# Gated scan: third tile weighed on VectorE and its cells summed by output products; first mixer's angle chain on GpSimd

### What is the reference?

```python
x = x + delta_rule_attention(layernorm(x))        # first mixer, 4 heads
x = x + window_transformer(layernorm(x))          # depth 2
x = x + state_space(...)                          # needs exp, cos, sin of a few columns:
    dt = exp(log_dt); Lam_r = -exp(log_Lam_real)
    mag = exp(Lam_r * dt); cos(Lam_imag * dt); sin(Lam_imag * dt)
...
# gated scan, 8 heads of 16 channels
gates = softmax(gate_logits, axis=-1)             # (T, 8, 16, 17)
a0, A = gates[..., 0], gates[..., 1:]
u = a0 * v
state = 0
for t in range(T):
    state = A[t] @ state + u[t]                   # ys[t] = state
x = x + ys.reshape(T, 128) @ W_out.T
...                                               # routed feedforward, twice in all
```

### What was edited?

Tile 2 of the scan is weighed by VectorE, right after its `select`, in place of GpSimd. Its `states` step is gone; instead TensorE makes 17 products of the cells (a stride of 17 elements in the weights) with `gwo`, summed in PSUM. The angle chain goes from VectorE to GpSimd, all of it after the step `off.4 3` and before `o_norm 0`; where one VectorE instruction did a multiply and an add with a scalar, GpSimd has two instructions, so 63 steps in place of 55. The eight products of the rotary table stay on VectorE.

```diff
@@ Delta.in_order
-                    next(beside, None)
+                    if once_after is None:
+                        next(beside, None)
+                    elif step == once_after:
+                        for _ in beside:
+                            pass
@@ Delta.vector
-                    "o_var": o_var, "o": o, "add": lambda j: o(j, DELTA_H - 1)}, state_angles(eng))
+                    "o_var": o_var, "o": o, "add": lambda j: o(j, DELTA_H - 1)}, scaled_turns(eng))
@@ Delta.pool
-                self.in_order(eng, base, DELTA_ORDER["pool"], {"norm": norm, "clear": clear, "off": off, "o_norm": o_norm})
+                self.in_order(eng, base, DELTA_ORDER["pool"], {"norm": norm, "clear": clear, "off": off, "o_norm": o_norm}, state_angles(eng), "off.4 3")
@@ SCAN_ORDER, "vector"
-                "... step 27, select 2, row 28, step 28, ... step 30, row 31, add 0, add 1, select 3, weigh 3, states 2, states 3, add 2, add 3",
+                "... step 27, select 2, weigh 2, row 28, step 28, ... step 30, row 31, add 0, add 1, select 3, weigh 3, states 3, add 2, add 3",
@@ SCAN_ORDER, "pool"
-                "... copied 25, copied 26, copied 27, weigh 2",
+                "... copied 25, copied 26, copied 27",
@@ Scan.tensor
                 for j in range(TILES):
-                    done("states", j)
+                    if j == SUMMED_BY_PRODUCTS:          # 2
+                        done("weighed", vector_weighed.index(j))
+                        cells = g_prefix[:, blocks_of(j)].rearrange("p b t c -> p (b t) c")
+                        for c in range(CELL):
+                            ins = eng.matmul(P[:, j, T * j:T * j + T], cells[:, :, c], gwo[:, :], start=c == 0, stop=c == CELL - 1)
+                        ins.then_inc(signals["out"], 1)
+                        continue
+                    done("states", min(j, TILES - 2))
                     eng.matmul(P[:, j, T * j:T * j + T], statesT[:, T * j:T * j + T], gwo[:, :], start=True, stop=True).then_inc(signals["out"], 1)
@@ state_angles, exp (likewise at its two other such places)
-                    step(eng.scalar_tensor_tensor(out=b, in0=a, scalar=part, in1=b, op0=ALU.mult, op1=ALU.add))
+                    step(eng.tensor_scalar(c, a, part, None, ALU.mult))
+                    yield
+                    ready()
+                    step(eng.tensor_tensor(b, b, c, ALU.add))
@@ the eight table products, split off
+        def scaled_turns(eng):
+            for _ in range(TURNS_FROM):                  # 60
+                yield
             eng.wait_ge(loaded["tables"], total["tables"])
             for l in range(DEPTH):
                 for j in range(TILES):
                     ins = eng.tensor_tensor(turnt[:, l, j, :, :], turnt[:, l, j, :, :], qk_scale[:, l, :, :], ALU.mult)
```

More of the change, by code:

```diff
@@ L328, in hybrid_layers, with in_order @@
             counts = delta_counts
-            def in_order(self, eng, base, order, steps_, beside=iter(())):
+            def in_order(self, eng, base, order, steps_, beside=iter(()), once_after=None):
                 eng.wait_ge(slot_free, base + SLOTS)
@@ L1754, in hybrid_layers @@
                 "turned 26, states 0, turned 27, turned 28, turned 29, step 16, row 17, step 17, row 18, step 18, row 19, step 19, row 20, step 20, row 21, step 21, "
-                "row 22, step 22, row 23, step 23, row 24, step 24, row 25, step 25, row 26, step 26, row 27, step 27, select 2, row 28, step 28, row 29, step 29, row "
-                "30, step 30, row 31, add 0, add 1, select 3, weigh 3, states 2, states 3, add 2, add 3",
+                "row 22, step 22, row 23, step 23, row 24, step 24, row 25, step 25, row 26, step 26, row 27, step 27, select 2, weigh 2, row 28, step 28, row 29, step 29, row "
+                "30, step 30, row 31, add 0, add 1, select 3, weigh 3, states 3, add 2, add 3",
             "pool": "scaled 0, scaled 1, scaled 2, scaled 3, input 0, input 1, input 2, scaled 4, scaled 5, input 3, scaled 6, copied 0, input 4, scaled 7, copied 1, input "
@@ L1768, in hybrid_layers @@
         pool_weighed = [int(step.split()[1]) for step in SCAN_ORDER["pool"].split(", ") if step.startswith("weigh")]
+        SUMMED_BY_PRODUCTS = 2
         vector_weighed = [int(step.split()[1]) for step in SCAN_ORDER["vector"].split(", ") if step.startswith("weigh")]
@@ L1780, in hybrid_layers @@
                 | {"prefix_product": TURNS * PRODUCTS_OF_TURN, "prefix_copied": TURNS * (LATER - 1)} \
-                | {k: TILES for k in ("projected", "last_kept", "ends_kept", "start_halved", "start_chosen", "states", "out")} \
+                | {k: TILES for k in ("projected", "last_kept", "ends_kept", "start_halved", "start_chosen", "out")} | {"states": TILES - 1} \
                 | {"row_turned": BLOCKS - 1, "block_ended": BLOCKS - 1, "cleared": 2, "weighed_pool": len(pool_weighed), "weighed": len(vector_weighed)}
@@ L2041, in table_steps @@
             return step, ready
-        table_step, ANGLE_STEPS = [0], 55
+        table_step, ANGLE_STEPS, TURNS_FROM = [0], 63, 60
         def state_angles(eng):
@@ L2086, in state_angles @@
             yield from exp(sm[:, 0:2], sp_[:, 0:2], sm[:, 2:4], sm[:, 4:6], sm[:, 6:8], 2)
-            step(eng.scalar_tensor_tensor(out=sm[:, 8:9], in0=sm[:, 0:1], scalar=-1.0, in1=sm[:, 1:2], op0=ALU.mult, op1=ALU.mult))
+            step(eng.tensor_tensor(sm[:, 8:9], sm[:, 0:1], sm[:, 1:2], ALU.mult))
+            yield
+            ready()
+            step(eng.tensor_scalar(sm[:, 8:9], sm[:, 8:9], -1.0, None, ALU.mult))
             yield
@@ L2112, in state_angles @@
                 ready()
-                step(eng.scalar_tensor_tensor(out=sm[:, 10:11], in0=sm[:, 11:12], scalar=float(-part), in1=sm[:, 10:11], op0=ALU.mult, op1=ALU.add))
+                step(eng.tensor_scalar(sm[:, 14:15], sm[:, 11:12], float(-part), None, ALU.mult))
+                yield
+                ready()
+                step(eng.tensor_tensor(sm[:, 10:11], sm[:, 10:11], sm[:, 14:15], ALU.add))
             yield
@@ L2121, in state_angles @@
             ready()
-            step(eng.tensor_tensor(sm[:, 13:14], sm[:, 14:15], sm[:, 12:13], ALU.min))
+            step(eng.tensor_scalar(sm[:, 13:14], sm[:, 14:15], sm[:, 12:13], None, ALU.min))
             yield
@@ L2125, in state_angles @@
             eng.tensor_scalar(sm[:, 13:14], sm[:, 13:14], float(np.pi / 2), None, ALU.add).then_inc(theta_ready, 1)
-            yield
+            assert table_step[0] == ANGLE_STEPS, table_step
+        def scaled_turns(eng):
+            for _ in range(TURNS_FROM):
+                yield
             eng.wait_ge(loaded["tables"], total["tables"])
-            assert table_step[0] == ANGLE_STEPS, table_step
             for l in range(DEPTH):
```

### Where does the old version spend its time?

How to read it: one execution, slowest core, us unless ns; L and a number is a source line. 1 busy time by engine, 2 the same in 40 slices (tenths; PEclk the granted TensorE clock), 3 DMA queues, 4 the chain that set the end, 5 groups by cost and what they waited for, 6 DMA issues and landing times.

```text
span 683.2 us, 19989 instructions; the slowest of 8 cores (679.9 to 683.2 us)
## 1 busy us (share of the span) xinstructions
PE 472.7 (69%) x8188; PEld 350.3 (51%) x8188; DVE 507.0 (74%) x1440; ACT 328.9 (48%) x914; POOL 225.3 (33%) x325
## 2 busy tenths in 40 slices
PE   3799565887579576787778679984248659983144
PEld 1587233763468233565457435662148559972114
DVE  4896799669967359866987777866866973686786
ACT  1632466557644146665666277872332662321114
POOL 4921496029961156003420200001112462263110
PEclk9999888999789678799889988996667755555566
DMA  7007200000000000000000000000000000000000
GB/s 196 2 4 228 92 1 1 2 1 1 0 2 1 0 1 1 1 1 2 1 1 2 0 1 2 2 2 0 0 0 1 1 3 1 0 0 0 0 0 16
DMA packets 4688, 9.81 MB, mean 14 GB/s; under 512 B 786, under 2 KB 2580, under 8 KB 4500
## 3 DMA queue, kind: packets, MB, share of 16 engines
q1 hardware_dynamic: 4628, 9.04, 4.8%
HBM read 8.78 MB, written 0.26 MB: 13 GB/s over the span
## 4 chain that ended last, share of the span: by engine, by line
PE 37%; DVE 36%; POOL 11%; issue 7%; ACT 7%; DMA 1%; DVEq 0%; SPq 0%; POOLq 0%; ACTq 0%
PE P L1977 6%; PE P L1472 3%; PE P L1033 3%; DVE bound L1600 2%; PE P L1001 2%; PE P L529 2%; DVE arena L1597 2%; PE P L991 2%; PE P L1008 2%; DVE small L727 2%; PE P L1488 2%; PE P L1691 1%; DVE arena L690 1%; DVE arena L691 1%; DVE small L696 1%
## 5 line engine op out<-in xcount | busy, mean ns | idle before, releaser
L1977 PE MATMUL P<-turnt,wqkv 32*32 32x17 f32 x3840 | 58.8, 210 | 0.0
L1977 PEld LDWEIGHTS P<-turnt,wqkv 32*32 32x32 f32 x3840 | 57.9, 152 | 0.0
L860 ACT ACTIVATE arena<-P,small 128x128 f32<-128x128 f32 x128 | 45.1, 382 | 17.4 <-DVE small L727 17.2
L928 POOL TENSOR_TENSOR small<-small,minus_half 128x1 f32<-128x1 f32 x16 | 8.8, 553 | 113.0 <-DVE small L754 112.6
L237 POOL TENSOR_TENSOR small<-small,minus_half 128x4 f32<-128x4 f32 x7 | 7.1, 1016 | 115.3 <-DVE small L1103 107.0
L1829 DVE STREAM_TRANSPOSE wqkv<-arena 128x512 f32<-128x512 f32 x30 | 20.7, 701 | 21.1 <-PE P L1977 20.9
L1402 ACT ACTIVATE arena<-P,small 128x128 f32<-128x128 f32 (+3 forms) x64 | 30.2, 525 | 12.4 <-DVE small L1329 12.1
L1904 ACT ACTIVATE turnt<-P 128x136 f32<-128x136 f32 x56 | 15.5, 282 | 37.5 <-PE P L1977 33.6
L953 PE MATMUL P<-wqkv,feedT 128*128 128x512 f32 x32 | 23.0, 808 | 13.2 <-ACT arena L853 7.8
L1960 PE MATMUL P<-feedT,gwa 128*128 128x128 f32 x136 | 23.0, 344 | 10.0 <-DVE arena L1813 9.4
L860 ACT ACTIVATION_READ_ACCUMULATOR arena<-P,small 128x1 f32 x128 | 28.4, 222 | 0.0
(11 more groups left out here) (352 smaller groups left out, 1504.8 us busy)
## 6 DMA issues: line engine op xcount, KB each, us to landing
wqkv<-in_L_ffn_wqkv SPq DMA_DIRECT2D x1, 1536.0 KB, 9.2
gwa<-in_gates_a SPq DMA_DIRECT2D x1, 1088.0 KB, 11.7
turnt<-in_rope SPq DMA_DIRECT2D x2, 512.0 KB, 10.3
w<-in_L_ffn_w SPq DMA_DIRECT2D x1, 682.0 KB, 12.4
fw<-in_routed_w SPq DMA_DIRECT2D x2, 320.0 KB
bf_tables<-in_bf_tables SPq DMA_DIRECT2D x1, 544.0 KB, 8.4
wwo<-in_window_wo SPq DMA_DIRECT2D x1, 512.0 KB, 10.6
masks<-in_masks SPq DMA_DIRECT2D x1, 384.0 KB, 5.3
```

What stands on the lines that cost most here:

```text
L860: ins = eng.activation(two("p", b, 1024)[:, KEYS * h:KEYS * h + KEYS], bank(0, 4 + 2 * b + h // 4)[:, KEYS * (h % 4):KEYS * (h % 4) + KEYS ...
L1977: ins = eng.matmul(bank_[rows, b], ring_gates[rows, k, TILE_BLOCKS * a + b], ring_factor[rows, k, TILE_BLOCKS * a + b], start=False, stop= ...
```

### How fast was the old version?

| | |
|---|---|
| median of 3 runs | 687.36 us (686.9 to 687.51) |
| profiled execution, its own time | 685.01 us |
| its span, slowest core | 683.2 us |
| spans of the 8 cores | 679.9 to 683.2 us |
| TensorE busy | 472.7 us (69%) |
| VectorE busy | 507.0 us (74%) |
| ScalarE busy | 328.9 us (48%) |
| GpSimd busy | 225.3 us (33%) |

### What happened to the run time?

Run time went down by 1.1%.

The kernel after the change takes 679.38 us (median of 4 runs, 678.72 to 680.36) against 687.13 us (median of 4, 685.91 to 687.51) for the kernel before in the same comparison. The ratio is 0.9891 with a 95% interval of 0.9874 to 0.9909, so 6.3 to 8.7 us less, 7.5 us at its middle. The profiled execution has a span of 676.9 us on its slowest core in place of 683.2 us. In some executions of these kernels the cores of one die show a lower granted clock and take some per cent longer; the ratios leave these executions out, the medians in microseconds do not.

What follows compares the result with a forecast made beforehand. It took VectorE to bound the scan's tail and the first mixer from 24.3 to 37.5 us, TensorE the mixer afterwards. 687.4 - 3.0 (tail) - 1.5 (mixer) = 682.9 us, range 680.0 to 686.2.

Steps and rivals of the forecast that it cites:

- both mechanisms: Scan's tail, net saving 2.6 to 3.5 us, taken as 3.0; first mixer without the small VectorE operations, 1.5 us.
- GpSimd's multiply did not run beside VectorE: Scan's tail: a step takes 4.33 us during the third tile's multiply; on VectorE that multiply needs 2.42, saving about 1.7.
- the reduction taken from VectorE: Scan's tail: one of two reductions, 2.37 of 4.74 us, leaves VectorE; with the moved multiply 4.1 us at most.
- The failed step: Scan's tail: products end near 637.5 us, last reduction near 636.0, so the last product waits up to 1.5 us.
- 0.26 us on each of the 34 instructions: 17 products in the scan's tail: four instructions take 1.20 us, one adds about 0.26, 34 about 8.8 us.
- the sum: Whole kernel: 687.4 less 3.0 for the scan's tail and 1.5 for the first mixer, 682.9 us.
- the small operations in the first mixer: Some 50 pipelined VectorE operations, about 0.1 us each, mostly hidden after 37.5 us when TensorE is full; saving 1.5 us.
- the chain takes some 20 us on GpSimd: First mixer: 62 operations at about 0.3 us fit GpSimd's idle 26.70 us, so following norms should not be late.
- The way to slower: Strided products at 0.8 us end the tail 2 us later; GpSimd operations at 0.5 delay the mixer 1.5: 691 us.

### Why the prediction missed

The main cause of the gain is the scan's tail: with that part of the change alone the kernel took 681.89 us in place of 686.46 us, 4.4 us less by the ratio, and the scan is 4.2 to 4.4 us shorter in the traces. The angle chain gives the rest: alone it took 2.2 us off by the ratio, with the mixer ending 2.0 us earlier on the median core. The prediction had both mechanisms, 3.0 and 1.5 us, and came to 682.9 us with a low end of 680.0 us; 679.38 us was measured.

- That GpSimd's multiply did not run beside VectorE, and moving it would save about 1.7 us: right. Done alone it made the scan 1.73 us shorter.
- That the reduction taken from VectorE is worth 2.37 us at most: right as a term. The failed step is the one behind it, that the last product waits up to 1.5 us for the 17 products, with a net saving for the tail taken as 3.0 us. The prediction put 0.26 us on each of the 34 instructions, 8.8 us; they took 7.81 us, 0.23 us each, and ended 0.34 us after the last reduction. The 0.26 us came from four instructions in 1.20 us, and that stretch holds the start of the first one. In the same trace two such instructions by themselves take 0.79 us, so two more add 0.41 us; by that pace 34 are some 7.4 us (an estimate).
- What the sum did not have: the last product is quicker than before, as it runs directly behind the 17 products and at a higher clock. Windows of the kernel after, around them:

```profile
621.00:627.00 6.00, 0.00 (x0) 0.00 (x0) 5.17 (x21) 0.41 (x1) 0.00 (x0) 0.50 0.00 0
627.00:631.00 4.00, 3.97 (x18) 3.97 (x18) 3.44 (x14) 0.41 (x1) 0.00 (x0) 0.50 0.01 2
631.00:635.00 4.00, 4.00 (x20) 3.88 (x19) 3.58 (x3) 0.00 (x0) 0.00 (x0) 0.90 0.00 0
635.00:641.00 6.00, 0.57 (x3) 0.50 (x2) 4.20 (x26) 1.78 (x9) 1.26 (x2) 0.80 0.00 0
```

and of the kernel before, in the same part of its tail, with its last product from the timeline:

```profile
637.00:641.00 4.00, 1.59 (x4) 1.00 (x4) 3.31 (x4) 0.00 (x0) 0.00 (x0) 0.50 0.00 0
641.00:647.00 6.00, 0.58 (x2) 0.50 (x2) 4.06 (x25) 1.93 (x9) 1.40 (x2) 0.50 0.00 0
```

```profile
640.13 0.79 PE L1986 MATMUL P<-gwo,statesT 128*128 128x128 f32 x2 [1.53 <-DVE statesT L1861]
```

  Before, TensorE was idle but for one product and at 1.2 GHz (0.50) up to the last product, which took 0.79 us and was done 0.84 us behind the last reduction. After, the products run without a break from 627.0 us, the granted clock is 0.50 until 631 us and 0.90 in the mean of the next 4 us, and the last product takes 0.39 us and is done 0.57 us behind the last reduction. So where the prediction took off up to 1.5 us, 0.3 us were gained. Not all of this is the clock. At 0.50 a second product directly behind another one added 0.41 us; after the change the last product is done 0.23 us behind the 17. By these rows some 0.2 us are due to the clock and the rest to its place directly behind the others (an estimate). The tail's sum is then 1.7 + 2.4 + 0.3, some 4.4 us; 4.2 us are measured with the scan's part alone, 4.4 us in the whole change. In all three kernels with the products the last stage is also shorter, 38.75 to 38.91 us against 39.20 to 39.34 us in the four without them. That this 0.4 us comes from the clock was not tested by itself.
- That the small operations in the first mixer cost about 0.1 us each and are mostly hidden once TensorE is full, 1.5 us in all: right in kind, too small. In the 13 us where VectorE is full their removal gave 2.0 us (13.04 to 11.02 us between the first and the last `W`, a VectorE step that each tile has once). Two operations there took 0.57 and 0.63 us, not 0.1, while GpSimd was at work:

```profile
30.22 0.63 DVE L2087 SCALAR_TENSOR_TENSOR sm<-sm 128x1 f32<-128x1 f32 x1
...
36.14 0.57 DVE L2062 SCALAR_TENSOR_TENSOR sm<-sm 128x1 f32<-128x1 f32 x1
```

  With the chain left on VectorE but kept out of this stretch, it was 1.7 us shorter, and all of that was lost again by the mixer's end. At the last state update the whole change has gained 3.1 us, and 0.9 us of that are given back by the last write of x. VectorE is full again there, and the change makes this end denser: all eight products of the rotary table, 0.41 us each, now come behind the last state update, where four of them came ahead of it before. What they would cost at another place was not tested. The last state update and the table products (first and last start), before and after:

```profile
67.93 0.29 DVE L409 TENSOR_TENSOR delta_state<-delta_state,arena 128x128 f32<-128x128 f32 x1
L2131 DVE TENSOR_TENSOR turnt<-turnt,qk_scale x8: 411/414/416, 65.5 to 69.9; 128x256 f32<-128x256 f32 x8
```

```profile
65.36 0.29 DVE L413 TENSOR_TENSOR delta_state<-delta_state,arena 128x128 f32<-128x128 f32 x1
L2157 DVE TENSOR_TENSOR turnt<-turnt,qk_scale x8: 408/410/417, 65.6 to 69.5; 128x256 f32<-128x256 f32 x8
```

- That the chain takes some 20 us on GpSimd and fits its idle time: right, 19.8 us, with 5.61 us to spare.
- The way to slower, products at 0.8 us each and GpSimd too late, did not come: a product of two instructions took 0.46 us (7.81 us over 17), and GpSimd's operations began every 0.3 us.

The miss is one of size: 4.5 us were forecast, 7.5 us measured by the ratio, 6.45 us seen in the ends of the two profiled executions. Of the difference, 1.4 us are the scan's tail, 0.5 us the mixer and 0.4 us the last stage, which the sum did not have at all; the rest is within the interval of the measurement.

### What carries over to other kernels?

The multiply given to GpSimd was no help here, as VectorE's next operation reads two operands from SBUF: look at the duration of the small VectorE operations beside such work, and if one of 0.2 us shows 4.3 us, compare the operation's time on either engine. When an idle TensorE is given work ahead of a product that others wait for, reckon both where that work ends and how fast the product then runs: here it took 0.39 us in place of 0.79 us. Take the cost of a product in a row from what one more adds, and not from the mean of a short row with its start. Small operations that fill a busy engine's gaps cost most where that engine is full, and a stage can have two such stretches: before you move them later, look at the window of the stage's end.

### What did the runs show of the hardware?

The 34 weight loads of the 17 products read cells 17 elements apart. Instructions of the kernel after by source line (duration ns min/median/max), and below them the gate projections of the kernel before, whose weights are contiguous:

```profile
L1995 PEld LDWEIGHTS P<-gwo,arena x34: 295/316/320, 627.0 to 634.3; 128*128 128x128 f32 x34
```

```profile
L1960 PEld LDWEIGHTS P<-feedT,gwa x136: 186/192/337, 512.1 to 544.4; 128*128 128x128 f32 x136
```

The strided loads take 295 to 320 ns whether the clock is 0.50 or 1.00; the contiguous ones take 192 ns in the median and 337 ns at most. The windows below have the contiguous products of the kernel before at either clock, then the strided ones of the kernel after (busy us of PE and PEld with their instructions, then the clock):

```profile
512.50:516.50 4.00, 4.00 (x20) 4.00 (x20) 0.50 0.02 4
518.00:520.00 2.00, 2.00 (x20) 2.00 (x19) 1.00 0.00 0
```

```profile
627.10:631.60 4.50, 4.50 (x20) 4.50 (x21) 0.50 0.01 2
631.80:634.60 2.80, 2.80 (x15) 2.80 (x13) 1.00 0.00 0
```

In a row, a contiguous instruction follows the one before it after 0.21 us at 0.50 and after 0.11 us at 1.00, a strided one after 0.22 us at either. So the stride costs next to nothing here while the clock is low, and once it rises the strided products do not become faster. The Trainium skill, page "SBUF — State Buffer", section "Door 1: The DMA port swizzle (why `[64,N]` ≈ `[32,N]`)", says that each access which crosses to a new 16-byte line pays a penalty; the loads at the higher clock agree with that, those at the lower do not show it.
